# A selective scan on one Trainium2 core: the product with B in two halves, each between two scans

## The chip, the cores and the metric

The kernel runs on one core of a Trainium2 chip. The metric is the time of one execution on the device in microseconds (us). Of the kernel before, three runs took 1613.58, 1618.29 and 1620.79 us; their median, 1618.29 us, is the time before.

The core's engines work side by side, each through its own list of instructions in order: TensorE (PE in the profile, its weight loads PEld), VectorE (DVE), ScalarE (ACT), GpSimd (POOL) and SyncE (SP), which here starts transfers. They meet through semaphores: an instruction can wait until a semaphore has reached a number, and can raise one when it is done. The program is written out engine by engine; no scheduler moves anything.

## The reference, cut to what matters

Four graph layers follow each other over 4096 nodes of 128 features, each with a residual and a layer norm: an attention layer, a graph convolution with a Mamba block, another graph convolution and a second attention layer that propagates twice. The change lies in the Mamba block, a recurrence over the nodes with 256 channels and 16 states:

```python
dA = jnp.exp(dt[:, :, None] * A[None])
dBu = dt[:, :, None] * B[:, None, :] * u[:, :, None]
def step(hst, inp):
    dAt, dBut, Ct = inp
    hst = dAt * hst + dBut
    return (hst, hst @ Ct)
y = ys + u * D_skip
```

For each state n and channel, h[t] = dA[t] h[t-1] + (dt u)[t] B_n[t]; the output is the sum over n of C_n[t] h_n[t].

## The kernel before, in words

Five stages follow each other: `attention_pass` as "gat", `mamba_stage`, `gcn_stage`, and `attention_pass` as "spread" and as "mix". Only `mamba_stage` is touched, and in it only VectorE's program.

The 256 channels are two halves (d = 0 and 1) of 128 partitions. The nodes are cut into 8 chunks of 512, and a chunk has 16 states, so there are 128 units, m = 16 c + n, for state n of chunk c. A unit goes through the engines like this:

- **TensorE** spreads row n of B over all partitions with one matmul into the PSUM tile `ps_B` (`spread`, L1235). There is one such tile, so the spread of unit m waits until the product of unit m - 1 has raised `B_used`.
- **VectorE** multiplies: `drive(m)` (L1565 to L1577) waits for `X_used` (a buffer of the ring of four X tiles is free) and `B_spread`, writes X = du * B for both halves, 1024 columns in one instruction (L1576), and raises `B_used`.
- **ScalarE** makes dA = exp(A dt) of 512 columns for each half (`decay`, L1438, L1445) into a ring of three PSUM tiles; exponential number i = 2 m + d waits until scan i - 3 is done.
- **VectorE** scans: two instructions of 512 columns (L1630), one per half, each waiting for its dA. They overwrite X.
- **ScalarE** copies the last column of X as the state for the next chunk (L1485), after both scans of the unit; this also tells GpSimd that X is ready.
- **GpSimd** multiplies X by C_n (L1116), which a transfer by SyncE has brought; **TensorE** adds X to the sum in PSUM with identity matmuls (`add`, L1251), two units late.

VectorE's order is: wait for `B_used` of m, scan half 0, scan half 1, `drive(m + 1)`, then the next unit. After state 1 it also takes the moments of h for the next chunk (`moments_h`, L1553 and L1556) and the gated output of the last chunk (`readout`, L1582); after state 7, the residual (L1587) and its moments.

Within the same units the other engines prepare chunk c + 1, one piece per state, in an order that is written out by hand. TensorE (from L1285) does `spread(m + 1)`, `add(m - 2)`, then four matmuls of the neighbour sum (`gather`, L1142, until chunk 5), then a piece: `hidden` at state 0 (L1153, L1156), `skip` at 2 (L1258), `turn` at 3 (L1176), `project_x` at 4 and 5 (L1184), `output` of the last chunk at 6 (L1169), `low_rank` at 9 (L1204), `times` at 10 and 11 (L1213), `project_z` at 14 and 15 (L1196). ScalarE does the two exponentials of unit m + 1, the state copy of unit m, then its piece: a relu at 0, normalisation at 2, `keep_x` at 4 and 5 (L1371), three convolution taps (L1387) at 5 to 7, `keep_u` at 8 (L1393, L1394: table load, silu, table load), `keep_dt` at 10 and 11 (L1428, L1429), `logs` at 11, `keep_z` at 14, `gate` at 15 (L1405 to L1408). GpSimd does its product with C and the tap additions (L1100) at states 5 to 7, dt and du (L1105, L1108) at 12.

VectorE's loop, shortened:

```python
dve.wait_ge(B_used, m + 1)
for d in range(D):
    dve.wait_ge(dA_ready, i + 1)
    dve.tensor_tensor_scan(x[:, d, :], ...).then_inc(scanned, 1)
if m + 1 < UNITS:
    drive(m + 1)
```

Of the kernel before, what the change touches and what calls it, by code (L numbers as in the profile page):

```python
# [27 lines left out]
ALU = mybir.AluOpType  # L28
# [820 lines left out]
def mamba_stage(nc, kept, dram):  # L849
    D = 2  # L850
# [5 lines left out]
    XRING = 4  # L856
# [3 lines left out]
    UNITS = STEPS * STATE  # L860
# [8 lines left out]
    with Arena(nc, "mamba") as a:  # L869
# [19 lines left out]
        du = [a.sb(f"du{k}", [P, D, CHUNK], F32) for k in range(2)]  # L889
# [9 lines left out]
        X = [a.sb(f"X{k}", [P, D, CHUNK], F32) for k in range(XRING)]  # L899
# [13 lines left out]
        ps_B = a.ps("B", [P, CHUNK])  # L913
# [46 lines left out]
        B_used = a.sem("B_used")  # L960
# [22 lines left out]
        def summed(m):  # L983

            c, n = divmod(m, STATE)
            return c * (STATE - len(PAIRED)) + n - sum(1 for p in PAIRED if p <= n) + (0 if n + 1 in PAIRED else 1)

        def pairs_added(m):

            c, n = divmod(m, STATE)  # L990
            return c * len(PAIRED) + sum(1 for p in PAIRED if p <= n)
# [13 lines left out]
        def per_tile(row):  # L1005
            return row.unsqueeze(1).broadcast_to([P, D, CHUNK])
# [513 lines left out]
        def _(dve):  # L1520
# [38 lines left out]
            def moments_h(k):  # L1559
                dve.wait_ge(h_relu, k + 1)  # L1560
                if k >= 3:
                    dve.wait_ge(x_offset, k - 2)
                moments(h, h_var)

            def drive(m):  # L1565
                c, n = divmod(m, STATE)
                if n == 0:
                    dve.wait_ge(du_ready, c + 1)
                if m >= XRING:
                    before = m - XRING  # L1570
                    if before % STATE + 1 in PAIRED:
                        dve.wait_ge(paired, pairs_added(before + 1))
                    else:
                        dve.wait_ge(X_used, summed(before))
                dve.wait_ge(B_spread, m + 1)
                dve.tensor_tensor(X[m % XRING][:, :, :], du[c % 2][:, :, :], per_tile(ps_B[:, :]), ALU.mult)\  # L1576
                    .then_inc(B_used, 1)  # L1577

            def readout(c):
                dve.wait_ge(X_used, (STATE - len(PAIRED)) * (c + 1))  # L1580
                dve.wait_ge(sz_ready, c + 1)
                dve.tensor_tensor(sz[:, :, :], ps_y[:, :, :], sz[:, :, :], ALU.mult).then_inc(y_ready, 1)  # L1582

            def residual(c):
                dve.wait_ge(xt_loaded, 16 * (c + 1))
                dve.wait_ge(o_done, c + 1)
                dve.tensor_tensor(xt[:, :, :], xt[:, :, :],  # L1587
                                  work[:, :].rearrange("p (b f) -> p b f", b=BLOCKS), ALU.add).then_inc(o_used, 1)

            def moments_x(c):  # L1590
                dve.wait_ge(o_used, c + 1)
                dve.wait_ge(h_offset, min(c + 3, STEPS))
                moments(xt, x_var)
# [22 lines left out]
            dve.wait_ge(consts, 3)  # L1616
            first_chunk()
            dve.drain()
            drive(0)
            for m in range(UNITS):  # L1620
                c, n = divmod(m, STATE)
                k = c + 1
                x = X[m % XRING]
                dve.wait_ge(B_used, m + 1)
                if c > 0:
                    dve.wait_ge(h_ready, m - STATE + 1)
                for d in range(D):
                    i = D * m + d
                    dve.wait_ge(dA_ready, i + 1)
                    dve.tensor_tensor_scan(x[:, d, :], dA[:, i % ARING, :], x[:, d, :],  # L1630
                                           state[:, n, d:d + 1], ALU.mult, ALU.add).then_inc(scanned, 1)
                if m + 1 < UNITS:
                    drive(m + 1)
                if n == 1:
                    if k < STEPS:
                        moments_h(k)
                    if c > 0:
                        readout(c - 1)
                if n == 7 and c > 0:
                    residual(c - 1)  # L1640
                    moments_x(c - 1)
# [335 lines left out]
```

## Time and profile before

| what | value |
|---|---|
| median of three runs | 1618.29 us (1613.58 to 1620.79) |
| the profiled execution, its own time | 1618.69 us |
| its span, first to last instruction | 1617.2 us |
| busy over the span | PE 84%, DVE 69%, ACT 62%, POOL 30% |
| recurrence, first scan to last readout | 363.6 to 905.1 us |
| scans (L1630) | 256, 314.3 us, mean 1269 ns |
| products with B (L1576) | 128, 153.2 us, mean 1197 ns |
| products with C (L1116) | 128, 301.0 us, mean 2355 ns |
| exponentials (L1445) | 256, 167.7 us, mean 678 ns |

One execution was profiled, and all rows are of that one. Times in a row are us from the start of its span. The timeline view lists instructions of one engine: start, length, engine, line, operation, what it writes and reads, how many follow each other, and in square brackets how long the engine had been idle just before and whose instruction ended that. Two scans that follow each other stand as one row with "x2". The view of waits sums such idle times by who ended them.

### The profile page before, as it was taken

Reading aid. Unit: us, or ns where it says so; the run is one execution under the profiler, and the core shown is the slowest. Engines: PE = TensorE matmul, PEld = TensorE weight load, DVE = VectorE, ACT = ScalarE, POOL = GpSimd, SP = SyncE. Lnnn points to the kernel's source line nnn. Section 1 sums busy time; section 2 is a strip of 40 time slices with the busy share of each in tenths; the row PEclk is TensorE's granted clock in tenths of the full one; section 3 lists DMA queues with packets and bytes.
Section 4 is the critical chain, followed back from the end, with each engine's and each line's share of the span. In section 5 each row is a group of like instructions: output and inputs, shape, how many; then the busy total and the mean of one; then the engine's idle time right before and its main releaser. Section 6 shows DMA issues by size and latency. Waiting matters only on the chain. (4 is left out here: it accounts for less than half of the span.)

```text
span 1617.2 us, 25753 instructions
## 1 busy us (share of the span) xinstructions
PE 1358.4 (84%) x8588; PEld 920.9 (57%) x8588; DVE 1123.4 (69%) x2134; ACT 996.3 (62%) x1789; POOL 480.9 (30%) x308
## 2 busy tenths in 40 slices
PE   5799799588898888988776399965899993899996
PEld 5678688433343343433322145534788883788885
DVE  3767466539899998989989433227667675777876
ACT  1887578346676767767674200007788873888873
POOL 1011000207777877768776211210000000000000
PEclk9899899789999999999989799987999997999998
DMA  8999910301222222221222455531101002112121
GB/s 112 109 121 116 99 39 13 85 18 52 73 71 67 66 72 74 65 76 62 74 81 72 111 149 156 169 92 45 33 19 39 19 20 60 46 32 65 32 59 34
DMA packets 153587, 113.15 MB, mean 70 GB/s; under 512 B 8072, under 2 KB 132016, under 8 KB 153264
## 3 DMA queue, kind: packets, MB, share of 16 engines
q1 hardware_dynamic: 118608, 89.30, 19.6%
q0 software_dynamic: 34864, 23.07, 13.7%
q8 instruction: 27, 0.44, 0.1%
q14 instruction: 40, 0.33, 0.1%
q10 hardware_dynamic: 48, 0.02, 0.0%
HBM read 135.13 MB, written 10.78 MB: 90 GB/s over the span
## 5 line engine op out<-in xcount | busy, mean ns | idle before, releaser
L1116 POOL TENSOR_TENSOR mamba_X<-mamba_X,mamba_C 128x1024 f32<-128x1024 f32 x128 | 301.0, 2355 | 148.1 <-ACT mamba_state L1485 142.2
L1630 DVE TENSOR_TENSOR_SCAN mamba_X<-mamba_dA,mamba_state,mamba_X 128x512 f32<-128x512 f32 x256 | 314.3, 1269 | 38.0 <-ACT mamba_dA L1445 35.0
L1251 PE MATMUL mamba_y<-mamba_X,kept_ident 128*128 128x512 f32 x512 | 250.2, 611 | 30.1 <-POOL mamba_X L1116 20.0
L439 PE MATMUL gat_bank<-gat_G,gat_m 128*128 128x259 f16 x2048 | 235.4, 279 | 28.5 <-issue 11.3
L439 PE MATMUL spread_bank<-spread_G,spread_m 128*128 128x260 f16 x2048 | 230.7, 275 | 28.9 <-DVE spread_m L641 25.1
L439 PE MATMUL mix_bank<-mix_G,mix_m 128*128 128x256 f16 x2048 | 227.9, 275 | 30.5 <-DVE mix_m L641 26.7
L439 PEld LDWEIGHTS gat_bank<-gat_G,gat_m 128*128 128x128 fp8e4 x2048 | 201.8, 99 | 62.0 <-issue 30.6
L439 PEld LDWEIGHTS mix_bank<-mix_G,mix_m 128*128 128x128 fp8e4 x2048 | 201.3, 99 | 57.0 <-issue 32.0
L439 PEld LDWEIGHTS spread_bank<-spread_G,spread_m 128*128 128x128 fp8e4 x2048 | 198.6, 97 | 61.1 <-issue 30.4
L1445 ACT ACTIVATE mamba_dA<-mamba_dt,mamba_A 128x512 f32<-128x512 f32 x256 | 167.7, 678 | 55.3 <-DVE mamba_X L1630 53.4
L478 ACT ACTIVATE spread_m<-spread_s_now,last_s2c 128x512 int8<-128x512 f32 x256 | 161.3, 711 | 16.4 <-PE spread_bank L439 15.4
L478 ACT ACTIVATE mix_m<-mix_s_now,last_s2c 128x512 int8<-128x512 f32 x256 | 161.3, 712 | 15.8 <-PE mix_bank L439 15.6
L478 ACT ACTIVATE gat_m<-gat_s_now,first_s2c 128x512 int8<-128x512 f32 x256 | 160.8, 714 | 10.1 <-PE gat_bank L439 7.0
L1251 PEld LDWEIGHTS mamba_y<-mamba_X,kept_ident 128*128 128x128 f32 x512 | 97.9, 195 | 116.9 <-issue 72.9
L1576 DVE TENSOR_TENSOR mamba_X<-mamba_du,mamba_B 128x1024 f32<-128x1024 f32 x128 | 153.2, 1197 | 12.3 <-PE mamba_B L1235 12.1
L1142 PE MATMUL mamba_ax_ps<-kept_adj,mamba_Gx 128*128 128x512 fp8e4 x512 | 131.7, 390 | 20.7 <-DVE mamba_Gx L1525 16.9
L1782 PE MATMUL gcn_ax_ps<-gcn_stage,gcn_Gx 128*128 128x512 fp8e4 x512 | 118.2, 385 | 27.6 <-DMA gcn_stage<-kept_adj 22.2
L1142 PEld LDWEIGHTS mamba_ax_ps<-kept_adj,mamba_Gx 128*128 128x128 f16 x512 | 50.7, 100 | 117.8 <-issue 57.6
L1782 PEld LDWEIGHTS gcn_ax_ps<-gcn_stage,gcn_Gx 128*128 128x128 f16 x512 | 50.1, 100 | 85.1 <-issue 33.2
L1235 PE MATMUL mamba_B<-mamba_bc,mamba_pick 96*128 96x512 bf16 x128 | 49.7, 388 | 47.6 <-DVE mamba_X L1576 46.6
L341 POOL TENSOR_TENSOR mix_rstd<-mix_rstd,mix_half 128x4 f32<-128x4 f32 x8 | 11.7, 1468 | 245.6 <-DVE mix_rstd L106 245.6
L286 POOL MEMSET mix_half<- 128x4 f32 x1 | 0.1, 101 | 260.6 <-POOLq L82 260.6
(306 smaller groups left out, 1582.8 us busy)
## 6 DMA issues: line engine op xcount, KB each, us to landing
mamba_C<-scratch_dt SPq DMA_DIRECT2D x128, 256.0 KB, 3.1
gcn_stage<-kept_adj SPq DMA_DIRECT2D x64, 256.0 KB, 2.7
kept_adj<-in_adjT POOLq DMA_DIRECT2D x7, 2048.0 KB, 42.5
spread_xt<-scratch_x SPq DMA_DIRECT2D x12, 256.0 KB, 3.7
mix_xt<-scratch_feat SPq DMA_DIRECT2D x12, 256.0 KB, 5.0
kept_adj<-in_xT SPq DMA_DIRECT2D x2, 1024.0 KB, 7.9
kept_adj<-in_adjT POOLq DMA_DIRECT2D x4, 512.0 KB, 10.1
gat_xt<-in_x SPq DMA_DIRECT2D x8, 256.0 KB, 6.6
```

Of the source, the lines that this page charges most:

```text
L286: pool.memset(half[:, :], -0.5).then_inc(half_ready, 1)
L341: pool.tensor_tensor(rstd[:, :, 1], rstd[:, :, 0], half[:, :], ALU.pow).then_inc(rstd_ready, 1)
L439: mm = pe.matmul(bank[2 * b + k][:, 0:part_width(k, wide)], mask, Gw[k][:, GROUP * g + t, :], start=(g == 0 and t == 0), stop=(g == GROUPS ...
L478: return act.activation(m2[:, g % RING, t, :].bitcast(I8), s_now[:, :], ACT.Sign, bias=s2c[:, i:i + 1])
L1116: pool.tensor_tensor(x, x, per_tile(C[m % CRING][:, :]), ALU.mult).then_inc(hC_ready, 1)
L1142: mm = pe.matmul(ps_ax[:, :], Gx[:, j, k, :], adj_u8[:, j, nodes(c)].bitcast(F8), start=(j == 0 and k == 0), stop=(j == TILES - 1 and k == 1))
L1235: pe.matmul(ps_B[:, :], pick[:, n:n + 1].broadcast_to([PARTS * ROWS, P]), bc[c % 2][:, :], start=True, stop=True).then_inc(B_spread, 1)
L1251: mm = pe.matmul(ps_y[:, d, :], ident[:, :], X[m % XRING][:, d, :], start=(n == 0), stop=(n == STATE - 1))
L1445: act.activation(dA[:, i % ARING, :], dt[c % 2][:, d, :], ACT.Exp, scale=A[:, d, n:n + 1])\
L1576: dve.tensor_tensor(X[m % XRING][:, :, :], du[c % 2][:, :, :], per_tile(ps_B[:, :]), ALU.mult)\
L1630: dve.tensor_tensor_scan(x[:, d, :], dA[:, i % ARING, :], x[:, d, :], state[:, n, d:d + 1], ALU.mult, ALU.add).then_inc(scanned, 1)
L1782: mm = pe.matmul(ps_ax[:, :], Gx[:, i, k, :], stage8[:, g % SLOTS, t, :], start=(i == 0 and k == 0), stop=False)
```

## The change

`drive` gets the half d as a second argument and multiplies 512 columns. Half 0 of the product for unit m + 1 now comes between the two scans of unit m, half 1 behind the second scan. Half 1 raises `B_used`, so both the spread after it and the next unit's first scan wait for half 1. The waits at the head of `drive` are issued before each half.

```diff
-            def drive(m):
+            def drive(m, d):
                 c, n = divmod(m, STATE)
                 if n == 0:
                     dve.wait_ge(du_ready, c + 1)
@@
                 dve.wait_ge(B_spread, m + 1)
-                dve.tensor_tensor(X[m % XRING][:, :, :], du[c % 2][:, :, :], per_tile(ps_B[:, :]), ALU.mult)\
-                    .then_inc(B_used, 1)
+                last = dve.tensor_tensor(X[m % XRING][:, d, :], du[c % 2][:, d, :], ps_B[:, :], ALU.mult)
+                if d == D - 1:
+                    last.then_inc(B_used, 1)
@@
-            drive(0)
+            for d in range(D):
+                drive(0, d)
@@
                     dve.tensor_tensor_scan(x[:, d, :], dA[:, i % ARING, :], x[:, d, :],
                                            state[:, n, d:d + 1], ALU.mult, ALU.add).then_inc(scanned, 1)
-                if m + 1 < UNITS:
-                    drive(m + 1)
+                    if m + 1 < UNITS:
+                        drive(m + 1, d)
```

## Rows read from the trace of the kernel before

**Rows 1.** Windows of the recurrence: stretch, its length, busy us (instructions) of each engine.

```profile
core 0: us, PE busy (x) PEld busy (x) DVE busy (x) ACT busy (x) POOL busy (x), PEclk, DMA share, GB/s
563.99:631.83 67.84, 60.11 (x198) 26.86 (x197) 61.14 (x67) 48.35 (x89) 52.35 (x30) 0.99 0.25 71
```

**Rows 2.** Waits of VectorE from 363 to 904 us: total, times, longest.

```profile
DVE mamba_X L1630 <- ACT mamba_dA L1445: 35.0, 29, 2.2
DVE mamba_X L1576 <- PE mamba_B L1235: 12.1, 9, 2.4
```

**Rows 3.** Timeline of VectorE, chunk 3: a product before the residual, and a plain unit.

```profile
597.22 1.20 DVE L1576 TENSOR_TENSOR mamba_X<-mamba_du,mamba_B 128x1024 f32<-128x1024 f32 x1
598.33 0.68 DVE L1587 TENSOR_TENSOR mamba_xt<-mamba_xt,mamba_work 128x512 f32<-128x512 f32 x1
599.04 0.87 DVE L1553 BATCH_NORM_STATS2 mamba_stats<-mamba_xt 128x6 f32<-128x128 f32 x4
...
612.65 2.46 DVE L1630 TENSOR_TENSOR_SCAN mamba_X<-mamba_dA,mamba_state,mamba_X 128x512 f32<-128x512 f32 x2
615.02 1.20 DVE L1576 TENSOR_TENSOR mamba_X<-mamba_du,mamba_B 128x1024 f32<-128x1024 f32 x1
616.25 2.46 DVE L1630 TENSOR_TENSOR_SCAN mamba_X<-mamba_dA,mamba_state,mamba_X 128x512 f32<-128x512 f32 x2
```

**Rows 4.** Timeline of VectorE, chunk 3, states 0 and 1.

```profile
567.40 1.22 DVE L1576 TENSOR_TENSOR mamba_X<-mamba_du,mamba_B 128x1024 f32<-128x1024 f32 x1 [0.95 <-PE mamba_B L1235]
570.34 2.46 DVE L1630 TENSOR_TENSOR_SCAN mamba_X<-mamba_dA,mamba_state,mamba_X 128x512 f32<-128x512 f32 x2 [1.71 <-ACT mamba_dA L1445]
572.71 1.20 DVE L1576 TENSOR_TENSOR mamba_X<-mamba_du,mamba_B 128x1024 f32<-128x1024 f32 x1
...
575.06 1.19 DVE L1582 TENSOR_TENSOR mamba_sz<-mamba_y,mamba_sz 128x1024 f32<-128x1024 f32 x1
```

**Rows 5.** Timeline of VectorE, chunk 3: the other waits for dA, states 7, 10 and 13.

```profile
594.84 2.46 DVE L1630 TENSOR_TENSOR_SCAN mamba_X<-mamba_dA,mamba_state,mamba_X 128x512 f32<-128x512 f32 x2 [0.70 <-ACT mamba_dA L1445]
...
609.04 2.46 DVE L1630 TENSOR_TENSOR_SCAN mamba_X<-mamba_dA,mamba_state,mamba_X 128x512 f32<-128x512 f32 x2 [1.61 <-ACT mamba_dA L1445]
...
621.01 2.46 DVE L1630 TENSOR_TENSOR_SCAN mamba_X<-mamba_dA,mamba_state,mamba_X 128x512 f32<-128x512 f32 x2 [1.19 <-ACT mamba_dA L1445]
```

**Rows 6.** Timeline of TensorE: chunk 3, states 0 to 3, and state 3 of chunk 6.

```profile
566.92 0.38 PE L1235 MATMUL mamba_B<-mamba_bc,mamba_pick 96*128 96x512 bf16 x1
...
571.66 0.38 PE L1235 MATMUL mamba_B<-mamba_bc,mamba_pick 96*128 96x512 bf16 x1
...
576.31 1.98 PE L1251 MATMUL mamba_y<-mamba_X,kept_ident 128*128 128x512 f32 x4 [1.47 <-DVE mamba_sz L1582]
...
580.71 0.38 PE L1235 MATMUL mamba_B<-mamba_bc,mamba_pick 96*128 96x512 bf16 x1
...
786.34 0.38 PE L1235 MATMUL mamba_B<-mamba_bc,mamba_pick 96*128 96x512 bf16 x1
```

**Rows 7.** Timeline of ScalarE, chunk 3: where it waited for TensorE and GpSimd.

```profile
591.46 0.60 ACT L1371 ACTIVATE mamba_xc<-mamba_work 128x512 f32<-128x512 f32 x1 [0.83 <-PE mamba_work L1184]
...
605.85 1.06 ACT L1393 ACTIVATE mamba_xc<-mamba_du 128x1024 f32<-128x1024 f32 x1 [0.67 <-POOL mamba_du L1100]
...
636.42 0.60 ACT L1407 ACTIVATE mamba_sz<-mamba_work 128x512 f32<-128x512 f32 x1 [3.51 <-PE mamba_work L1196]
```

**Rows 8.** Timeline of GpSimd, chunk 3: the first tap addition.

```profile
594.21 2.35 POOL L1100 TENSOR_TENSOR mamba_du<-mamba_du,mamba_dt 128x1024 f32<-128x1024 f32 x1 [1.09 <-ACT mamba_dt L1387]
```

**Rows 9.** Timeline of VectorE: state 0 of chunk 0, state 3 of chunks 6 and 7.

```profile
367.27 1.22 DVE L1576 TENSOR_TENSOR mamba_X<-mamba_du,mamba_B 128x1024 f32<-128x1024 f32 x1 [1.19 <-PE mamba_B L1235]
368.52 2.46 DVE L1630 TENSOR_TENSOR_SCAN mamba_X<-mamba_dA,mamba_state,mamba_X 128x512 f32<-128x512 f32 x2
...
784.74 2.46 DVE L1630 TENSOR_TENSOR_SCAN mamba_X<-mamba_dA,mamba_state,mamba_X 128x512 f32<-128x512 f32 x2
...
853.92 1.22 DVE L1576 TENSOR_TENSOR mamba_X<-mamba_du,mamba_B 128x1024 f32<-128x1024 f32 x1 [1.49 <-PE mamba_B L1235]
855.18 2.46 DVE L1630 TENSOR_TENSOR_SCAN mamba_X<-mamba_dA,mamba_state,mamba_X 128x512 f32<-128x512 f32 x2
```

## The prediction, made before the changed kernel ran

> **What bounds the kernel now.** I read the windows by chunk first, then VectorE's waits, then the timelines of the engines through one chunk. In a chunk of 67.84 us VectorE is busy 61.14 [rows 1]: it is the busiest engine, but it does not bound the chunk alone. Its idle time is 35.0 us of waits for dA, 29 of them, and 12.1 us of waits for the spread of B [rows 2]. In chunk 3 there are five such stops: at state 0 for the spread, then before the first scans of states 1, 7, 10 and 13 for dA [rows 4, 5]; chunks 1 to 5 repeat this.
>
> So the question is what ends those waits. Followed back, they form a chain through other engines. The scan of state 1 starts at 570.34 when dA comes. VectorE then does that unit, the moments and the readout, at 575.06. TensorE had waited 1.47 us for the readout and adds from 576.31 [rows 6]; from there it works without a pause until ScalarE takes its projection at 591.46, after waiting for it [rows 7]. The taps follow, and at 594.21 GpSimd begins five instructions of 2.35 us back to back [rows 8]; the silu at 605.85 waits for the last [rows 7]. ScalarE's work then releases the scans of states 10 and 13 [rows 5]. From there GpSimd's products, TensorE's late adds and the gate at 636.42, which waited 3.51 us for TensorE [rows 7], lead to the dA of the next state 1. VectorE is on this chain only in state 1, and at state 10, where its product gates TensorE's next piece. In the rest of chunks 1 to 5 its own work has cover: the four waits for dA, 0.70 us the shortest.
>
> **The price of two halves.** Removed: 128 instructions of 1024 columns; added: 256 of 512. A plain unit is 2.37 us from its first scan to the product (two scans, 1.19 each) and 1.23 from the product to the next scan, which waits for the product's end: 3.60 us [rows 3]. A product followed by something that does not wait for it takes 1.11 (597.22 to 598.33), so 0.12 of the 1.23 is that wait [rows 3]. No row has the half product; the nearest is the residual, 512 columns, one operand in PSUM as here, 0.71 to an instruction that waits for it [rows 3]. The first half is not waited for by the scan behind it, so 0.71 - 0.12 = 0.59, taken as 0.60; the second is, so 0.71. Together 1.31 against 1.23: **0.08 us more per unit**. The bounds: 0 if columns alone cost (twice 0.555 and 0.12), and 0.19 if both halves take the full 0.71. I take 0.08 because it is built on the residual row. The repeated semaphore waits cost nothing while the scan ahead of them is running, 1.19 us; where VectorE stands idle they cost next to nothing either.
>
> The Trainium skill (VectorE: DVE Perf Modes, section The DRAIN you can't avoid) says the opposite of the 0.12: the pipe empties after every instruction, and a semaphore between two costs nothing extra. By that rule both halves take 0.71 and the unit pays 0.19. The rows speak against it: 1.11 without the wait and 1.23 with it [rows 3].
>
> **The new place of the wait for B.** This is the larger term. The product came 2.37 us after a unit's first scan; the first half comes after 1.19. A spread later than that now holds up the first half, and the second scan stands behind it. Also, TensorE may spread only after the second half, which ends just where the product ended, so it has half the time. X_used asks nothing new: the add that frees the buffer stands before the spread on TensorE. SyncE's transfers and GpSimd's queue are passed by nothing.
>
> State 1, chunks 1 to 5. The spread at 571.66 ends at 572.04 [rows 6]; VectorE starts 0.10 after a spread's end (567.30 to 567.40 [rows 4, 6]), so the first half starts at 572.14. It could start at 570.34 + 1.19 = 571.53 [rows 4]. Then half 0.60, scan 1.19, half 0.60 (what follows, the moments, does not wait for it): the moments begin at 574.53. Before it was 572.71 + 1.11 = 573.82 [rows 4]. That is 0.71 us, on the chain: the readout is 0.71 later and TensorE with it.
>
> State 0, chunks 1 to 5. From the late spread's arrival the rest of the unit took 1.23 to 1.25; now it takes 0.60 + 1.19 + 0.71 = 2.50, as a whole scan comes behind it. 567.40 + 2.50 = 569.90, before dA at 570.34 [rows 4]: nothing. The cover is 0.44 us; without it the unit would cost 1.25.
>
> States 2 to 9. At state 3 the spread ends at 581.09 [rows 6], both it and VectorE 0.71 later than now, and the first half is due about 0.15 before it; state 7 is similar. With five times 0.08 that is about 0.6, below the 0.70 that VectorE waits at state 7 [rows 5]: nothing, though by little. The second scan ends 0.6 later in each unit, and with it the state copy; ScalarE waits there for TensorE or GpSimd anyway [rows 7]. State 10 passes its 0.08 on. So **each of chunks 1 to 5 costs 0.71 + 0.08 = 0.79, five 3.95**.
>
> Chunk 0. The spread of state 0 is late behind the gathers, and no dA wait follows: the next scan comes 1.25 after the product starts [rows 9]. Now 2.50: +1.25. VectorE gates TensorE until state 4: with the product ahead of the loop, states 1 to 3 and state 10 five times 0.08. **1.65.**
>
> Chunk 6 has no gathers, so state 1's spread is in time. At state 3 the spread ends at 786.72 [rows 6] and reaches VectorE at 786.82; the first half is due at 784.74 + 1.19 = 785.93 [rows 9]: 0.89 late. VectorE's later product then holds TensorE's projections. With 0.08 for states 1 to 4, less the 0.08 by which TensorE is itself later, and 0.08 for state 10: **1.2.**
>
> Chunk 7 prepares nothing, and VectorE bounds it. State 3: 1.26 from the late product to the next scan [rows 9], now 2.50: +1.24. Thirteen other units at 0.08: 1.04. **2.3.**
>
> Sum: 1.65 + 3.95 + 1.2 + 2.3 = 9.1 us. The profiled execution took 1618.7, so 1627.8; it stood 0.4 above the median, so against the median of 1618.3 the forecast is **1627.4 us, 0.56% slower**. A measurement of this kernel tells about 0.5% (8.1 us) from no change, so it is near that edge.
>
> **The rivals.**
> *Covered.* The 0.71 of state 1 goes into the dA waits of 0.70, 1.61 and 1.19 that follow [rows 5], if the chain into the taps starts not at the readout but at the hidden matmuls. Against: TensorE's 1.47 us of waiting for the readout [rows 6]. 9.1 - 3.55 = 5.5: 1623.8. Chance 0.25.
> *Not slower: the dA slot comes back earlier.* Between a unit's second scan and the end of the next first scan lay 1.23 + 1.19 = 2.42 us, now 0.71 + 1.19 = 1.90, so ScalarE's second exponential, which waits for that scan, can run 0.52 earlier behind the state copy. If the 29 dA waits [rows 2] start there, they shrink by up to 29 x 0.52 = 15.1, and from 0.31 each they outweigh the 9.1: 1612 at the most. Against: before the waits of states 7, 10 and 13 ScalarE waited for TensorE and GpSimd, not for a scan [rows 7]. 0.07.
> *Worse: the covers break.* The margins are thin, 0.1 us at state 7 and 0.44 at state 0. If in each chunk one more scan that ends 0.60 later reaches the chain, it costs 8 x 0.60 = 4.8 more: 1632.2. For it: the state copy, GpSimd's product and TensorE's add all hang on the second scan. 0.18.
> *Every half waits for its pipe*: a first half takes 0.71 as well. Some 35 units on the chain at 0.11 give 3.9 more: 1631. Against: a product without that wait is 0.12 shorter [rows 3]. 0.05. This is what the rule of the Trainium skill (VectorE: DVE Perf Modes, section The DRAIN you can't avoid) would make of it.
>
> **How the numbers follow.** The forecast has 0.45. TensorE's four adds behind a wait took 1.98 us in chunk 3 [rows 6]; I allow 3 us either way for such differences between executions. Slower by over 0.5% means above 1626.4: 0.6 of the forecast's 0.45, nearly all of the last two rivals, a little of the covered case: 0.53. Faster: 0.05, from the slot rival. The rest, 0.42, is within 0.5%. The range from 1620 to 1636 takes in the covered case less 3 and the broken covers plus 3; the slot rival lies outside.
>
> **What would show it.** Right: halves of about 0.68 us, plain units of 3.68 instead of 3.60; waits for the spread before first halves at state 1 of chunks 1 to 5 (0.6 us), state 3 of chunks 6 and 7; chunks 1 to 5 each 0.8 us longer, chunk 7 by 2.3; the dA waits at states 10 and 13 about as long as before, less 0.1 to 0.5. Wrong: the wait at state 7 shrinks and chunk lengths stay (covered); dA waits vanish (slot); new waits for dA at other states, or a chunk longer by over 1.3 us (covers broken); plain units of 3.8 us (pipe).

## The result and the profile after

| | before | after |
|---|---|---|
| median of the runs, us | 1619.02 (1613.58 to 1620.79, 4 runs) | 1634.16 (1632.14 to 1637.2, 4 runs) |
| profiled execution: span, own time, us | 1617.2, 1618.7 | 1630.6, 1632.14 |
| recurrence, first scan to the end of the last readout, us | 541.5 | 554.6 |

The ratio of the times is **1.0087, 95% interval 1.0069 to 1.0106**; the medians are 15.1 us apart, where 9.1 were forecast. The side was right and the time lies in the range; the size came out at six tenths of what was measured. In the profiled pair the recurrence is 13.1 us longer and the span 13.4, so the rest of the kernel has next to no part in it.

What changed in VectorE's work shows in the groups of the page. The first two lines are the scan (L1630 in the kernel before) and the product, with busy time and mean ns, then the idle time ahead of the group and what ended most of it. The two lines under the dots are VectorE's waits from 360 to 922 us: total, times, longest.

```profile
L1632 DVE TENSOR_TENSOR_SCAN mamba_X<-mamba_dA,mamba_state,mamba_X 128x512 f32<-128x512 f32 x256 | 327.1, 1278 | 23.8 <-ACT mamba_dA L1445 20.5
L1576 DVE TENSOR_TENSOR mamba_X<-mamba_du,mamba_B 128x512 f32<-128x512 f32 x256 | 169.8, 664 | 28.9 <-PE mamba_B L1235 28.0
...
DVE mamba_X L1576 <- PE mamba_B L1235: 28.0, 25, 3.8
DVE mamba_X L1632 <- ACT mamba_dA L1445: 20.5, 28, 2.1
```

Against [rows 2] the waits for dA fell from 35.0 to 20.5 us, and those for the spread of B rose from 12.1 in 9 places to 28.0 in 25. VectorE did not wait less: it came later to the dA, since it had stood at the spread.

The windows by chunk (the columns of [rows 1]) say where the 13.1 us are. Shown are chunks 0, 2, 3, 4, 6 and 7.

```profile
363.42:430.74 67.32, 57.81 (x179) 24.13 (x178) 59.38 (x73) 43.81 (x81) 46.92 (x24) 0.97 0.19 52
499.39:568.03 68.64, 60.09 (x198) 26.84 (x197) 62.46 (x82) 48.39 (x89) 52.42 (x30) 1.00 0.24 70
568.03:638.36 70.33, 61.78 (x197) 27.30 (x196) 62.80 (x83) 48.57 (x89) 52.43 (x30) 0.97 0.22 68
638.36:710.62 72.26, 63.40 (x199) 27.80 (x198) 62.93 (x82) 48.30 (x89) 52.41 (x30) 0.96 0.24 66
779.27:847.80 68.53, 52.20 (x137) 22.30 (x136) 62.35 (x82) 48.32 (x89) 52.44 (x30) 0.91 0.24 70
847.80:918.01 70.21, 49.78 (x117) 19.92 (x115) 61.04 (x73) 31.45 (x59) 43.08 (x22) 0.92 0.27 75
```

| chunk | 0 | 1 | 2 | 3 | 4 | 5 | 6 | 7 | sum |
|---|---|---|---|---|---|---|---|---|---|
| before | 64.67 | 67.87 | 67.84 | 67.83 | 69.31 | 67.83 | 66.16 | 69.99 | 541.5 |
| after less before | 2.65 | 0.78 | 0.81 | 2.49 | 2.96 | 0.81 | 2.37 | 0.21 | 13.08 |
| forecast | 1.65 | 0.79 | 0.79 | 0.79 | 0.79 | 0.79 | 1.2 | 2.3 | 9.1 |

Chunks 1, 2 and 5 are what was forecast to 0.02 us. Of the others from 1 to 5, chunks 3 and 4 lost more, and it is there that the column of the granted clock is down, 0.97 and 0.96 against 1.00. (Chunk 4 had low clock at its start before the change as well, 69.31 us against 67.84; beside an undisturbed chunk it is 4.4 longer.) So there are two stories, and I take them apart: the late spread, and TensorE's clock.

**The late spread** is in the timeline of VectorE, chunk 3, state 1, a plain unit and state 7 (start, duration, and in brackets the wait before it):

```profile
574.20 1.28 DVE L1632 TENSOR_TENSOR_SCAN mamba_X<-mamba_dA,mamba_state,mamba_X 128x512 f32<-128x512 f32 x1 [0.47 <-ACT mamba_dA L1445]
576.01 0.69 DVE L1576 TENSOR_TENSOR mamba_X<-mamba_du,mamba_B 128x512 f32<-128x512 f32 x1 [0.53 <-PE mamba_B L1235]
576.61 1.28 DVE L1632 TENSOR_TENSOR_SCAN mamba_X<-mamba_dA,mamba_state,mamba_X 128x512 f32<-128x512 f32 x1
577.81 0.66 DVE L1576 TENSOR_TENSOR mamba_X<-mamba_du,mamba_B 128x512 f32<-128x512 f32 x1
578.39 0.86 DVE L1553 BATCH_NORM_STATS2 mamba_stats<-mamba_ax 128x6 f32<-128x128 f32 x4
...
588.25 1.28 DVE L1632 TENSOR_TENSOR_SCAN mamba_X<-mamba_dA,mamba_state,mamba_X 128x512 f32<-128x512 f32 x1
589.46 0.66 DVE L1576 TENSOR_TENSOR mamba_X<-mamba_du,mamba_B 128x512 f32<-128x512 f32 x1
590.03 1.27 DVE L1632 TENSOR_TENSOR_SCAN mamba_X<-mamba_dA,mamba_state,mamba_X 128x512 f32<-128x512 f32 x1
591.23 0.66 DVE L1576 TENSOR_TENSOR mamba_X<-mamba_du,mamba_B 128x512 f32<-128x512 f32 x1
591.92 1.28 DVE L1632 TENSOR_TENSOR_SCAN mamba_X<-mamba_dA,mamba_state,mamba_X 128x512 f32<-128x512 f32 x1
...
599.40 1.28 DVE L1632 TENSOR_TENSOR_SCAN mamba_X<-mamba_dA,mamba_state,mamba_X 128x512 f32<-128x512 f32 x1 [0.18 <-ACT mamba_dA L1445]
600.90 0.69 DVE L1576 TENSOR_TENSOR mamba_X<-mamba_du,mamba_B 128x512 f32<-128x512 f32 x1 [0.21 <-PE mamba_B L1235]
```

In state 1 the first half stands 0.53 us for the spread, the second scan behind it starts 2.41 after the first (in a plain unit 590.03 - 588.25 = 1.78), and the moments begin 578.39 - 574.20 = 4.19 us after the unit's first scan. Before, by [rows 4], that was 573.82 - 570.34 = 3.48: 0.71 later. The plain unit between the dots takes 591.92 - 588.25 = 3.67 against 3.60 [rows 3]. At state 7 the wait for dA is down from 0.70 [rows 5] to 0.18: the cover held, with little to spare.

**The clock** is in two short windows at the adds and the gather of state 9, the first in chunk 3, the second in chunk 1, which was not disturbed (same columns, the granted clock third from the end).

```profile
610.20:613.20 3.00, 3.00 (x6) 0.88 (x5) 2.30 (x3) 2.75 (x3) 2.84 (x4) 0.50 0.06 21
471.60:474.60 3.00, 2.99 (x10) 1.50 (x11) 3.00 (x4) 2.35 (x3) 3.00 (x2) 1.00 0.23 87
```

The granted clock is 0.50 in the one and 1.00 in the other, that is 1.2 and 2.4 GHz. TensorE's timeline has the same instructions in both; ahead of the dots is chunk 1:

```profile
471.61 0.39 PE L1235 MATMUL mamba_B<-mamba_bc,mamba_pick 96*128 96x512 bf16 x1 [2.50 <-DVE mamba_X L1576]
471.84 1.88 PE L1251 MATMUL mamba_y<-mamba_X,kept_ident 128*128 128x512 f32 x4
473.56 1.03 PE L1142 MATMUL mamba_ax_ps<-kept_adj,mamba_Gx 128*128 128x512 fp8e4 x4
...
608.89 0.39 PE L1235 MATMUL mamba_B<-mamba_bc,mamba_pick 96*128 96x512 bf16 x1 [2.50 <-DVE mamba_X L1576]
609.12 2.59 PE L1251 MATMUL mamba_y<-mamba_X,kept_ident 128*128 128x512 f32 x4
611.50 1.91 PE L1142 MATMUL mamba_ax_ps<-kept_adj,mamba_Gx 128*128 128x512 fp8e4 x4
```

After the same wait of 2.50 us for VectorE's product the adds take 2.59 instead of 1.88 and the gather 1.91 instead of 1.03. The kernel before has a wait there too, of 2.09:

```profile
603.88 0.39 PE L1235 MATMUL mamba_B<-mamba_bc,mamba_pick 96*128 96x512 bf16 x1 [2.09 <-DVE mamba_X L1576]
604.11 1.88 PE L1251 MATMUL mamba_y<-mamba_X,kept_ident 128*128 128x512 f32 x4
```

What follows in chunk 3 is late by that much: its states 10, 11 and 12 together are 1.78 us longer than before (0.93, 0.30 and 0.55; in chunk 2 and its like about 0.07), and 2.49 less 1.7 is the 0.79 of the forecast.

### The profile page after: what moved, and what is told of

The parts are those of the page before. It is cut to its first block and busy times, and to the rows that moved or that the text cites. A ratio compares the mean times of both kernels' runs of the same rounds, so it can differ in the third digit from the quotient of the medians.

```text
span 1630.6 us, 26006 instructions
## 1 busy us (share of the span) xinstructions
PE 1367.4 (84%) x8588; PEld 925.1 (57%) x8588; DVE 1133.6 (70%) x2262; ACT 997.2 (61%) x1789; POOL 482.0 (30%) x308
## 5 line engine op out<-in xcount | busy, mean ns | idle before, releaser
L1632 DVE TENSOR_TENSOR_SCAN mamba_X<-mamba_dA,mamba_state,mamba_X 128x512 f32<-128x512 f32 x256 | 327.1, 1278 | 23.8 <-ACT mamba_dA L1445 20.5
L1251 PE MATMUL mamba_y<-mamba_X,kept_ident 128*128 128x512 f32 x512 | 254.4, 620 | 31.4 <-POOL mamba_X L1116 18.9
L439 PE MATMUL spread_bank<-spread_G,spread_m 128*128 128x260 f16 x2048 | 231.9, 276 | 29.6 <-DVE spread_m L641 25.8
L1576 DVE TENSOR_TENSOR mamba_X<-mamba_du,mamba_B 128x512 f32<-128x512 f32 x256 | 169.8, 664 | 28.9 <-PE mamba_B L1235 28.0
L1142 PE MATMUL mamba_ax_ps<-kept_adj,mamba_Gx 128*128 128x512 fp8e4 x512 | 133.3, 393 | 20.5 <-DVE mamba_Gx L1525 16.7
```

The source lines that it names most:

```text
L439: mm = pe.matmul(bank[2 * b + k][:, 0:part_width(k, wide)], mask, Gw[k][:, GROUP * g + t, :], start=(g == 0 and t == 0), stop=(g == GROUPS ...
L1142: mm = pe.matmul(ps_ax[:, :], Gx[:, j, k, :], adj_u8[:, j, nodes(c)].bitcast(F8), start=(j == 0 and k == 0), stop=(j == TILES - 1 and k == 1))
L1251: mm = pe.matmul(ps_y[:, d, :], ident[:, :], X[m % XRING][:, d, :], start=(n == 0), stop=(n == STATE - 1))
L1576: last = dve.tensor_tensor(X[m % XRING][:, d, :], du[c % 2][:, d, :], ps_B[:, :], ALU.mult)
```

## The experiments

Two theories stood at the start. By the first, the loss is the late spread: interleaving alone is harmless, and the waits at states 0, 1, 3 and 7 make it. By the rival, the halves themselves or their order (a price for every unit, or more second scans reaching the chain) make it. The clock came as the third, after the first runs.

**The change a second time** (no edit), to see what of the chunk lengths returns.

> The changed kernel once more, beside the others. Theory (late spread): the first half waits for the spread of B and the second scan stands behind it; chunks 1 to 5 cost 0.8 us each again where TensorE's clock stays at its upper level, chunk 0 at least 1.3. Rival (clock): the stretches at the lower clock fall in other chunks than in the first profile; the total then scatters by some 3 us, 1632 to 1637. Rival (price of the halves): every chunk costs the same each time, and plain units are longer than 3.70 us.

1634.43 us (1631.93 to 1636.5), ratio 1.008, 1.0062 to 1.0098. The total returned, the places did not: chunk 5 is again +0.82, but chunks 1 to 4 are now +2.48, +2.49, +4.03 and +2.78, with low granted clock at state 9 of chunks 2, 3 and 4 and state 15 of chunks 0, 2 and 3. So +0.8 is the change's own, and the pieces of 1.7 us above it move from execution to execution.

**Both halves behind the second scan.** The halves stay, the place goes back.

```diff
-                    if m + 1 < UNITS:
+                if m + 1 < UNITS:
+                    for d in range(D):
                         drive(m + 1, d)
```

> Two halves of the product, both behind the second scan, so nothing stands between the scans. Late spread: the spread is due as late as before the change, and only the 0.06 us per plain unit is left, on some 28 units that have no cover: 2 us over the kernel before, ratio 1.000 to 1.003. Price of the halves: the whole loss stays, 13 us or more, ratio 1.008. Clock: like the price only if the lower clock comes with the longer unit.

1623.5 us, ratio 1.0022, 1.0009 to 1.0036. Its VectorE timeline in chunk 3 and its window of that chunk:

```profile
588.25 1.26 DVE L1576 TENSOR_TENSOR mamba_X<-mamba_du,mamba_B 128x512 f32<-128x512 f32 x2
589.55 2.46 DVE L1632 TENSOR_TENSOR_SCAN mamba_X<-mamba_dA,mamba_state,mamba_X 128x512 f32<-128x512 f32 x2
```

```profile
566.49:634.44 67.95, 60.20 (x197) 26.75 (x196) 62.18 (x82) 48.45 (x89) 52.40 (x30) 0.99 0.22 70
```

Two halves take 1.30 to the next scan, 0.07 above the 1.23 of the whole product [rows 3]: the same price as interleaved. Chunks 1 to 5 are +0.10 to +0.17 instead of +0.78, so the place of the first half makes nearly all of a chunk's loss.

**Only the states with a late spread, and all but those.** LATE = (0, 1, 3, 7). One kernel interleaves outside LATE alone:

```diff
-                    if m + 1 < UNITS:
+                    if m + 1 < UNITS and n not in LATE:
+                        drive(m + 1, d)
+                if m + 1 < UNITS and n in LATE:
+                    for d in range(D):
                         drive(m + 1, d)
```

> Halves everywhere; between the scans at all states but 0, 1, 3 and 7, where the spread comes late; there both stand behind the second scan. Late spread: as good as with both behind, 2 us over the kernel before, ratio 1.000 to 1.003. Price: 13 us over. If it is the second scan's later end in every unit that costs (state copy and GpSimd's product hang on it): still some 8 us over.

1624.25 us, ratio 1.0023, 1.0011 to 1.0034; chunks 2, 3 and 5 are +0.11 to +0.13. Interleaving where the spread is in time costs no more than halving does. (In its profiled execution chunks 1 and 6 are some 3.1 longer, with low clock at state 8 or 9 of them and at state 0 or 1.)

The other interleaves in LATE alone and keeps the whole product elsewhere:

```diff
-                    if m + 1 < UNITS:
+                    if m + 1 < UNITS and n in LATE:
                         drive(m + 1, d)
+                if m + 1 < UNITS and n not in LATE:
+                    whole(m + 1)
```

> The product in one piece, except at states 0, 1, 3 and 7, where the halves stand between and behind the scans. Late spread: nearly the whole mechanical loss, 1.25 in chunk 0, 0.6 to 0.7 in each of chunks 1 to 5, 0.9 in chunk 6, together 6 us and what the clock adds, ratio 1.004 to 1.008. Price of the halves: a quarter of the loss, 3 us, ratio 1.002.

1636.23 us, ratio 1.0098, 1.0079 to 1.0117: no better than the whole change, though three quarters of the units are as before. It is also more than the 1.004 to 1.008 that was expected; in its trace chunks 4 and 5 had low clock at states 9 and 15. The window of its chunk 2 and its timeline at state 1 (the scan is L1643 here, the half L1577):

```profile
499.31:567.85 68.54, 60.00 (x199) 26.80 (x198) 61.71 (x70) 48.52 (x89) 52.33 (x30) 1.00 0.23 70
```

```profile
574.19 1.28 DVE L1643 TENSOR_TENSOR_SCAN mamba_X<-mamba_dA,mamba_state,mamba_X 128x512 f32<-128x512 f32 x1 [0.47 <-ACT mamba_dA L1446]
576.01 0.69 DVE L1577 TENSOR_TENSOR mamba_X<-mamba_du,mamba_B 128x512 f32<-128x512 f32 x1 [0.53 <-PE mamba_B L1236]
578.38 0.87 DVE L1554 BATCH_NORM_STATS2 mamba_stats<-mamba_ax 128x6 f32<-128x128 f32 x4
```

The moments come 4.19 after the first scan, as in the change; chunks 1 to 3 are +0.71 to +0.73, the state-1 term without the 0.08 of state 10. **The four states hold the loss**; the rival of a price for every unit falls.

**The spread of state 1 in time.** In the change, the projection `hidden`, which TensorE did ahead of that spread, goes behind it:

```diff
                 if m + 1 < UNITS:
                     spread(m + 1)
+                if n == 1 and k < STEPS:
+                    hidden(k)
...
-                    if n == 0:
-                        hidden(k)
```

> The changed kernel with TensorE's hidden matmuls moved behind the spread of state 1 instead of ahead of it, so that this spread arrives about 1 us earlier. Late spread: the 0.6 us per chunk at state 1 go, chunks 1 to 5 cost 0.1 to 0.3 us instead of 0.8 where the clock is at its upper level, the total falls by 3 us, ratio 1.004 to 1.007. If the halves or the later second scan cost the time: ratio stays at 1.008.

1628.48 us, ratio 1.0056, 1.0039 to 1.0073. VectorE's state 1 in chunk 3, and TensorE's spread for it:

```profile
573.61 1.28 DVE L1632 TENSOR_TENSOR_SCAN mamba_X<-mamba_dA,mamba_state,mamba_X 128x512 f32<-128x512 f32 x1 [0.48 <-ACT mamba_dA L1445]
574.81 0.66 DVE L1576 TENSOR_TENSOR mamba_X<-mamba_du,mamba_B 128x512 f32<-128x512 f32 x1
577.16 0.86 DVE L1553 BATCH_NORM_STATS2 mamba_stats<-mamba_ax 128x6 f32<-128x128 f32 x4
```

```profile
573.82 0.38 PE L1235 MATMUL mamba_B<-mamba_bc,mamba_pick 96*128 96x512 bf16 x1
```

The spread ends 0.61 before the first half wants it, the moments come at 3.55 instead of 4.19, and chunks 2, 3 and 5 are +0.16 (chunk 1, behind low clock at the turn from chunk 0, is +1.84). The control is the same edit in the kernel before:

> Control: the kernel before with the same move on TensorE. There the product came late enough for the spread, so the move should change nothing: ratio 0.999 to 1.001, chunks 1 to 5 within 0.2 us. If it gains 3 us as well, the gain of the other run says nothing about the change.

1620.3 us, ratio 1.0009, 0.9994 to 1.0024; chunks 2 to 5 are within 0.02 (chunk 1 had low clock). The whole product, due one scan later, did not wait for that spread; only the half does. This settles state 1.

**Does the readout begin the chain?** The rival "covered" said that what is late at the readout is hidden later. In the kernel before, the readout goes ahead of the moments:

```diff
                 if n == 1:
-                    if k < STEPS:
-                        moments_h(k)
                     if c > 0:
                         readout(c - 1)
+                    if k < STEPS:
+                        moments_h(k)
```

> The kernel before with the readout ahead of the moments at state 1, so that TensorE gets it 1.2 us earlier. If the chain of a chunk starts at the readout, as the prediction has it: 0.3 to 0.7 us less in each of chunks 1 to 5 (the wait for dA at state 7, 0.70, is the most there is), ratio 0.998 to 0.999. If the chain starts at the hidden matmuls (the covered rival): nothing, ratio 1.000, or slower because the moments are later.

1619.16 us, ratio 1.0000, 0.9987 to 1.0012. Alone, that reads as "covered". The windows of its chunks 1 and 3 say otherwise:

```profile
427.56:497.90 70.34, 63.61 (x199) 27.67 (x198) 61.12 (x66) 48.69 (x89) 52.41 (x30) 0.95 0.24 68
...
566.54:633.82 67.28, 60.45 (x198) 26.70 (x197) 61.13 (x66) 48.52 (x89) 52.42 (x30) 0.99 0.23 71
```

Chunk 3 is 0.55 shorter than before, so the chain does begin at the readout. The readout came 1.23 earlier; not all of it came through, since the wait for dA ahead of state 7, 0.70 before, was nearly used up (the unit ahead of it takes 3.72 instead of 4.27, and a plain one 3.60). Chunks 1, 2 and 5 had low clock at state 9 and came out +2.48, +0.80 and +0.80: the clock took the gain back. That made the clock the question of the next runs.

**TensorE kept busy.** Into the change I put matmuls with zero weights that add zeros to the neighbour sum of the chunk after next (in the last two chunks, whose sum is read by nobody, they write it). They leave nothing of the computation out.

```diff
+            def idle_sums(c, count):
+                for j in range(count):
+                    pe.matmul(ps_ax[:, :], zero[:, :], adj_u8[:, j, nodes(min(c + 2, STEPS - 1))].bitcast(F8),
+                              start=(c + 2 >= STEPS), stop=(c + 2 >= STEPS))
...
+                if n == 15:
+                    idle_sums(c, 10)
+                if n == 2 and c > 0:
+                    idle_sums(c, 5)
...
+                if n == 8:
+                    idle_sums(c, 8)
```

> The changed kernel with additional matmuls of zero weights, added to the neighbour sum where TensorE would wait: 5 at state 2, 8 at state 8, 10 at state 15. If part of the loss is TensorE's clock, which fell to its lower level at state 9 of two or three chunks of the changed kernel and of none of chunks 1 to 5 before: the clock stays at its upper level through chunks 1 to 5, these all cost 0.8 us, and the total falls by 3 to 6 us, ratio 1.004 to 1.006. If the clock plays no part: ratio stays at 1.008, or grows by the additional matmuls.

1622.54 us, ratio 1.0022, 1.0012 to 1.0032, below the 1.004 to 1.006 that was expected. The kernel before with the same matmuls:

> The kernel before with the same additional matmuls. Its own trace had the lower clock in chunks 4, 6 and 7. Clock: these lose 1.4, 1 and 2 us, the total falls by 4 to 5 us, ratio 0.997; the changed kernel with these matmuls should then stand 7 to 8 us above this one, which is the loss without the clock: 1.8 in chunk 0, 0.8 in each of chunks 1 to 5, about 1.2 in chunk 6 and 0.9 in chunk 7. If the matmuls only add work: ratio 1.000 or above.

1614.41 us, ratio 0.9971, 0.9958 to 0.9983. The windows of chunks 0, 3, 6 and 7, the change with these matmuls first, then the kernel before with them:

```profile
363.72:430.24 66.52, 60.19 (x197) 25.01 (x196) 59.27 (x73) 43.88 (x81) 46.92 (x24) 0.99 0.17 52
567.57:636.21 68.64, 65.05 (x221) 28.93 (x220) 62.46 (x82) 48.39 (x89) 52.46 (x30) 1.00 0.24 70
773.80:839.75 65.95, 53.27 (x161) 22.62 (x160) 62.13 (x83) 48.21 (x89) 52.46 (x30) 1.00 0.24 73
839.75:907.52 67.77, 48.49 (x139) 20.35 (x137) 61.03 (x73) 31.43 (x59) 43.10 (x22) 1.00 0.27 78
```

```profile
363.78:428.07 64.29, 59.24 (x197) 24.87 (x196) 58.27 (x56) 44.20 (x81) 46.66 (x24) 1.00 0.18 54
563.79:631.63 67.84, 65.06 (x222) 28.89 (x221) 61.13 (x66) 48.37 (x89) 52.41 (x30) 1.00 0.23 71
767.36:832.88 65.52, 53.23 (x162) 22.63 (x161) 61.13 (x67) 48.50 (x89) 52.35 (x30) 1.00 0.25 73
832.88:899.99 67.11, 48.79 (x140) 20.48 (x138) 60.10 (x58) 31.01 (x59) 43.29 (x22) 1.00 0.25 79
```

The granted clock is 0.99 or 1.00 in all of them, and the change costs 2.22, 0.79, 0.82, 0.80, 1.09, 0.77, 0.43 and 0.67 us in the eight chunks: **7.6 us**, where 13.1 stood in the first pair of traces.

Of chunk 0's 2.22, 0.6 is still the clock. A stretch of low clock that begins ahead of the recurrence reaches 1.40 us into chunk 0 in the first of the two traces (that is its 0.99) and 0.14 in the second. The gathers ahead of the spread for which state 0 waits take 0.66 longer there:

```profile
360.60 6.72 PE L1145 MATMUL mamba_ax_ps<-kept_adj,mamba_Gx 128*128 128x512 fp8e4 x20
...
360.73 6.06 PE L1145 MATMUL mamba_ax_ps<-kept_adj,mamba_Gx 128*128 128x512 fp8e4 x20
```

So that spread starts 3.44 us after the first scan (at 363.72) instead of 2.85 (363.78). Without these 0.59 the change costs **7.0 us with the clock up**. By the ratios it is 1.0022 / 0.9971 = 1.0051, 8.2 us, where the two measurements without the matmuls have 1.0087 and 1.0080, some 13 to 14 us. So the clock took 5 to 6 us of the loss, and it already cost the kernel before 0.29%.

**The same, at state 8 alone** (the 8 matmuls of state 8; those of states 2 and 15 left away), to see which falls matter.

> The changed kernel with additional matmuls at state 8 alone, ahead of the spread for which TensorE waits 2.50 us there (2.09 before the change). If the clock that the change loses is lost at this wait: no lower clock at state 9 of chunks 1 to 5, the dips at state 15 remain, and the total falls by 3 to 5 us, ratio 1.005. If the other two places matter as much: under 2 us, ratio 1.007.

1628.52 us, ratio 1.0046, 1.0029 to 1.0063: more than half of what all the matmuls gave back (0.34 of 0.58%, from 1.0080, each to within some 0.2%). State 9 has no low clock in any of chunks 1 to 5; it is low at state 0 of chunks 1 and 4 (chunk 1 is +2.48) and state 1 of chunk 6. There are two places to guard, the wait at state 9 and the one at the chunk's turn.

**Both cures together**: busy TensorE and the spread of state 1 ahead of `hidden`, in the change.

> The changed kernel with the additional matmuls and with the hidden matmuls behind the spread of state 1. Late spread: chunks 1 to 5 cost 0.16 us each instead of 0.80, the total is 3 us under the changed kernel with the additional matmuls alone, ratio 1.000 to 1.001 against the kernel before. Price of the halves or the later second scan: no gain over the additional matmuls alone, ratio 1.002.

1619.45 us, ratio 0.9999, 0.9989 to 1.0009, with the window of its chunk 3:

```profile
565.55:633.55 68.00, 64.88 (x221) 28.94 (x220) 62.34 (x82) 48.31 (x89) 52.46 (x30) 1.00 0.25 71
```

Against the change with busy TensorE, its recurrence is 3.9 us shorter: 0.63 to 0.65 in each of chunks 1 to 5, which is the spread, and 0.67 in chunk 0, which is mostly the low clock at its start that this trace does not have. What then remains over the kernel before with the same matmuls, 3.7 us, is the price of the halves, 1.15 at state 0 of chunk 0, and 0.3 in chunk 4 that comes up again below. Even cured, the interleaving returns nothing.

**A faster kernel**: the kernel before, with the readout ahead of the moments and busy TensorE (3 matmuls at state 2, in the last two chunks alone).

> The kernel before with the readout ahead of the moments and the additional matmuls at states 8 and 15 (at state 2 only in the last two chunks). The readout alone gave 0.5 us in the chunks without the lower clock and lost 1.3 in those with it. If the clock stays up: 0.5 us in each of chunks 1 to 5 on top of the additional matmuls alone, ratio 0.995 to 0.997, a version that beats both. If the later wait at state 13 takes the gain back: as with the matmuls alone.

1612.58 us, ratio **0.9957**, 0.9945 to 0.9969; it beats both kernels. Its interval overlaps that of the kernel before with busy TensorE alone (0.9958 to 0.9983), so what the readout adds to it is read from the chunks. Its chunk 3:

```profile
562.14:629.43 67.29, 64.34 (x217) 28.28 (x216) 61.12 (x66) 48.51 (x89) 52.40 (x30) 1.00 0.23 71
```

All of chunks 1 to 5 are 0.53 to 0.55 shorter than an undisturbed chunk of the kernel before, where without the added matmuls only some were. That is the 0.55 of the readout moved forward, now in all five chunks: the readout begins the chain.

## Why the prediction was right, and where it was not

**The price of two halves** was forecast at 0.08 per plain unit and measured 0.06 to 0.07. A first half takes 590.03 - 589.46 = 0.57 to the scan behind it, a second 591.92 - 591.23 = 0.69, where 0.60 and 0.71 were taken. The residual was the right row to build on; it is 0.02 slower. This also decides against "every half waits for its pipe" (plain units of 3.8): the step to the next instruction is 0.12 longer only where that one waits for the half's end. The Trainium skill (VectorE: DVE Perf Modes, section The DRAIN you can't avoid) has the next instruction wait until the pipe is empty, and a semaphore add nothing to that; the trace disagrees here too, 0.57 without the wait and 0.69 with it. The prediction left out that the same section lets a next instruction that is not held start earlier; with that, the 0.57 agrees.

**State 1, chunks 1 to 5**, the main term, was right in each part: the first half starts 1.81 after the first scan (forecast 1.80), the moments 0.71 later than before. The sum of a chunk, 0.77 to 0.82 where the clock stayed up, agrees with 0.79; only chunk 4 has more. "Covered" falls: moving the readout forward shortens an undisturbed chunk by 0.55, moving it back by 0.71 lengthens it.

**State 0** cost nothing in chunks 1 to 5 (its unit came out 0.18 shorter in chunk 3) and 1.23 in chunk 0, where 1.25 was forecast. (With the added matmuls it is 1.83, and 1.24 without the 0.59 of low clock.)

**States 2 to 9** stayed covered, as "nothing, though by little" said. State 3's half waits and its unit is 0.26 longer, state 7's is 0.38 longer; the waits for dA take it up, before state 7 (0.70 to 0.18) and before state 10 (the unit of state 9 is 0.44 shorter).

**The rival of the dA slot** falls: the waits for dA did shrink by 14.5 us, nearly the 15.1 that it allowed, and the kernel became slower all the same. Nor did the halves between the scans at the twelve other states alone gain anything over halves behind the scans: 0.11 to 0.13 a chunk against 0.10 to 0.12. The runs with halves behind the scans show the same from the other side: with both halves behind the second scan the waits for dA are back at 29.6 us and the time is 11 us lower.

**The covers** did not break in the way that rival named. Its sign, chunks longer by over 1.3 us, did appear in chunks 0, 3, 4 and 6, and its time, 1632.2, is nearest to the result; but no further second scan reached the chain: with the clock up chunk 3 costs 0.80.

**What was wrong** are two terms, and both are TensorE's clock.

The first is the step that failed, in its own words: "I allow 3 us either way for such differences between executions". The row behind it, adds of 1.98 instead of 1.88 [rows 6], is no difference between executions: behind the readout the four adds take 1.98 in each of chunks 1 to 5, in both traces, at a granted clock of 1.00 in chunk 3 before. What differs between executions is the granted clock, and it has a side: filling TensorE's waits gave back 0.58% in the changed kernel (1.0080 to 1.0022), 0.57% with the spread in time (1.0056 to 0.9999), and 0.29% in the kernel before. In the first pair of traces it is worth some 6 us (13.1 less 7.0), and it stood at 0 in the sum. In the change TensorE waits longer for VectorE (2.50 for 2.09 before the spread of state 9), and filling that wait alone gave back more than half. But that the longer wait is what lowers the clock more often is not shown: the count of low clock behind it, in the last section, goes both ways.

The second is chunks 6 and 7, 1.2 and 2.3. Both were built on the late spread of state 3 [rows 9], and that spread was late because TensorE ran slow in that execution. A window of the kernel before, just ahead of it in chunk 6, shows the clock at 0.50:

```profile
781.50:784.00 2.50, 2.50 (x3) 0.96 (x4) 2.50 (x3) 1.06 (x3) 1.08 (x3) 0.50 0.29 105
```

With the clock up, state 3 costs 0.06 in both chunks, and the chunks 0.43 and 0.67: 1.1 instead of 3.5. In the first pair of traces chunk 7 came out at 0.21, because the low clock over its states 1 to 3 in the trace of before was gone from there after (state 3 became 1.54 shorter), while state 0, under low clock in both, became 0.95 longer. The chunks' granted clock should have been read before rows of those chunks were used as a base.

Chunk 0 looks like a third, 1.65 against 2.65, and is the clock as well: the excess is 0.87 at state 3, behind a stretch of low clock at state 2. With the clock up the chunk costs 2.22 - 0.59 = 1.63.

So the 9.1 is the 7.0 that the change costs with the clock up, with 2.4 too much in chunks 6 and 7 and 0.3 too little in chunk 4. These 0.3 go with a step at state 7 of that chunk, ahead of a wait of 2.81 instead of 2.50 before TensorE's spread of state 9: from one instruction of the moments (L1556) to the next VectorE takes 0.31 us instead of 0.07, and waits for nothing that the profile shows. All eight traces in which every product is in halves have this step in that place, the other six do not; why is open.

That the measured time lies in the range is luck: the range reached to 1636 for covers that might break, and they held; the clock, which stood at 0 in the sum, brought the time there.

## What to carry to other kernels

Splitting an operation so that a piece of it goes between two dependent instructions moves that piece's due time forward: before doing it, read for every place when the producer delivers, because on an engine that works in order a late piece also holds up the instruction behind it. Where a few places are late, move the producer forward or leave those places as they were; the rest of the interleaving then costs only its instructions, and here it gained nothing. And compare undisturbed stretches first: here the time of a run could say "no difference" while an undisturbed chunk was 0.55 us shorter.

## What the runs showed of the hardware

TensorE's clock was the surprise. It fell to the lower of its two levels behind some of TensorE's waits, and not behind others of the same length: after one of 2.50 us the adds and the gather took 2.59 + 1.91 = 4.50 instead of 1.88 + 1.03 = 2.91. Filling the waits with matmuls that add zeros (8, 10, and 5 in a chunk) cut 0.29% from the kernel before and some 0.6% from the changed one (a ratio of 1.0022 where it had 1.0080), although TensorE then did more. The timeline of the change with these matmuls, at the place shown above, has a wait of 0.78 where 2.50 stood:

```profile
605.77 1.89 PE L1152 MATMUL mamba_ax_ps<-kept_adj,mamba_zero 128*128 128x512 fp8e4 x8
608.43 0.39 PE L1243 MATMUL mamba_B<-mamba_bc,mamba_pick 96*128 96x512 bf16 x1 [0.78 <-DVE mamba_X L1591]
```

The Trainium skill (TensorE: Matmul & The Clock Gate, section A second HAM failure mode: psum-queue depth-cycling) tells of a kernel whose short idle times between groups of matmuls made the clock go up and down; these traces agree in kind, from other waits.

What decides in which chunk it falls stays open. Over chunks 1 to 5 the same wait of 2.09 before state 9's spread was followed by low clock in none (before), one (the control with the spread first) and three of five chunks (the readout first); a wait of 2.44 in two (halves at the four states alone); a wait of 2.50, 2.81 in chunk 4, in two and three (the change, twice) and in none (the change with the spread first). With the waits filled to 1.1 or less it was none, in all kernels. The length of that one wait is then not all that counts, and no run here separated the rest. At a chunk's turn it is not VectorE that TensorE waits for: ahead of the low clock at state 15 of chunk 3, after the change, it had waited 2.38 us for GpSimd's product, about as long as in the kernel before (2.50).
